# One more table by matmul for the last two tiles of a DLRM tower, and groups counted by tile

**Trace summary.** The page is one execution under the profiler, slowest core; times in us unless marked ns, Lnnn a source line. Parts: engine busy times, 40 slices in busy tenths (PEclk is TensorE's granted clock), DMA queues, the critical chain, the costliest instruction groups (busy, mean ns, idle before and its releaser), DMA issues.

```text
span 374.7 us, 9263 instructions
## 1 busy us (share of the span) xinstructions
PE 345.0 (92%) x3768; PEld 300.4 (80%) x3768; DVE 214.9 (57%) x460; ACT 108.3 (29%) x200; POOL 267.0 (71%) x272
## 2 busy tenths in 40 slices
PE   3888898889999999999999999998899999998986
PEld 2666676678887889999888889987888889987875
DVE  2989996532598992422399982322099992322100
ACT  2566722222221212333312113323211212232321
POOL 5777877777777777777777777777777777777300
PEclk9999999999999999999999999999899999999999
DMA  7999716465668312454556312555447512444420
GB/s 190 256 268 259 205 42 180 106 146 126 149 143 174 79 49 51 98 132 114 137 128 176 96 50 58 107 129 123 119 105 163 132 49 56 91 101 97 83 40 21
DMA packets 71138, 45.24 MB, mean 121 GB/s; under 512 B 53100, under 2 KB 59628, under 8 KB 71096
## 3 DMA queue, kind: packets, MB, share of 16 engines
q1 hardware_dynamic: 60578, 25.80, 30.3%
q0 software_dynamic: 8448, 17.32, 18.6%
q10 hardware_dynamic: 2070, 1.53, 1.5%
HBM read 38.75 MB, written 5.87 MB: 119 GB/s over the span
## 4 chain that ended last, share of the span: by engine, by line
PE 69%; DMA 7%; DVE 7%; issue 7%; POOL 5%; SPq 2%; ACT 2%; ACTq 1%; POOLq 0%
PE ps_hot L719 16%; PE ps_hot L721 16%; PE ps_tr_h L777 8%; PE ps_hot L764 7%; PE ps_tr_h L748 6%; DVE onehot L527 6%; POOL rows L482 5%; PE ps_dot_h L799 5%; PE ps_dot_h L764 5%; DMA dots<-in_tbl 2%; DMA dots_scratch<-dots 2%; PE ps_hot L737 2%; DMA rows<-in_tbl,cold_ids 1%; PE ps_hot L738 1%; DMA hot_ids<-in_hot_ids 1%
## 5 line engine op out<-in xcount | busy, mean ns | idle before, releaser
L482 POOL DMA_INDIRECT rows<-in_tbl,cold_ids x264 | 266.1, 1008 | 82.3 <-issue 70.7
L527 DVE TENSOR_SCALAR onehot<-hot_ids,row_number 125x512 fp32r<-125x512 int32 x336 | 146.7, 491 | 4.0 <-DMA hot_ids<-in_hot_ids 1.9
L719 PE MATMUL ps_hot<-onehot,table_hi 125*128 125x512 f32 x336 | 134.0, 399 | 14.0 <-DVE onehot L527 13.6
L721 PE MATMUL ps_hot<-onehot,table_lo 125*128 125x512 f32 x336 | 132.8, 395 | 0.0
L719 PEld LDWEIGHTS ps_hot<-onehot,table_hi 125*128 125x128 f32 x336 | 64.2, 191 | 31.9 <-issue 10.7
L721 PEld LDWEIGHTS ps_hot<-onehot,table_lo 125*128 125x128 f32 x336 | 64.2, 191 | 13.1
L543 DVE COPY eT<-ps_tr_h 128x512 f32<-128x512 f32 (+1 forms) x36 | 23.3, 648 | 65.4 <-PE ps_tr_h L748 65.4
L635 ACT COPY eT<-ps_hot 128x512 f32<-128x512 f32 x40 | 26.7, 669 | 105.4 <-PE ps_hot L721 105.4
L777 PE MATMUL ps_tr_h<-zT,w 128*128 128x128 f32 x360 | 49.8, 278 | 1.6 <-issue 1.6
L777 PEld LDWEIGHTS ps_tr_h<-zT,w 128*128 128x128 f32 x360 | 45.0, 193 | 2.3 <-issue 2.2
L748 PE MATMUL ps_tr_h<-ident,rows 128*128 128x128 f32 x264 | 41.5, 279 | 5.6 <-DMA rows<-in_tbl,cold_ids 4.9
(11 more groups left out here) (46 smaller groups left out, 146.1 us busy)
## 6 DMA issues: line engine op xcount, KB each, us to landing
hot_ids<-in_hot_ids SPq DMA_DIRECT2D x40, 256.0 KB, 5.1
dots_scratch<-dots SPq DMA_DIRECT2D x62, 87.8 KB
rows<-in_tbl,cold_ids POOLq DMA_INDIRECT x264, 2.6
zT<-dots_scratch SPq DMA_DIRECT2D x47, 58.5 KB
w<-in_tbl SPq DMA_DIRECT2D x3, 448.0 KB
dots<-in_tbl SPq DMA_DIRECT2D x2, 560.0 KB
dots<-in_tbl SPq DMA_DIRECT2D x2, 448.0 KB
w<-in_tbl SPq DMA_DIRECT2D x1, 560.0 KB
```

What stands on the lines that cost most here:

```text
L482: pool.indirect_dma_start(out=rows[k % NR][:, f, :], out_offset=None, in_=x["cold"][f][:, :], in_offset=bass.IndirectOffsetOnAxis(ap=cold_ ...
L527: dve.tensor_scalar(onehot[:, c % NO, :], hot_ids[h % NI][0:CR, :], row, None, ALU.is_equal).then_inc(onehot_ready, 1)
L719: pe.matmul(ps_hot[h % 2][:, :], table_hi[:, c, :], onehot[:, c % NO, :], start=(c == FROM[h]), stop=False)
L721: pe.matmul(ps_hot[h % 2][:, :], table_lo[:, c, :], onehot[:, c % NO, :], start=False, stop=(c == FROM[h + 1] - 1)).then_inc(onehot_used, 1)
```

**Starting point.**

| what | value |
|---|---|
| median of 3 runs | 377.95 us (377.1 to 379.17) |
| the profiled execution, time | 376.58 us |
| its span | 374.7 us |
| PE busy | 345.0 us (92%) |
| GpSimd busy | 267.0 us (71%) |
| DVE / ACT busy | 214.9 us (57%) / 108.3 us (29%) |
| gathers, L482, 264 of them | mean 1008 ns |
| copies of transposed groups, DVE, L543 | mean 648 ns |

**Reference program.**

```python
e = jnp.stack([tbl_0[ids[:, 0]], ..., tbl_26[ids[:, 26]]], axis=1)   # (2048, 27, 128), float32
z = dot[:, idx]              # dot = einsum('bnd,bmd->bnm', e, e), idx: the 351 pairs i < j
h = jnp.concatenate([z, dense_ctx], axis=1)
h = jnp.maximum(h @ W_top1 + b_top1, 0.0)      # 367 -> 512
h = jnp.maximum(h @ W_top2 + b_top2, 0.0)      # 512 -> 256
y = h @ W_top3                                 # 256 -> 1
```

**Modification.** The list HALVES names the pairs of tiles (supertile, half) whose 11th table is looked up by matmul: the four of the first two supertiles, and now (3, 1), tiles 14 and 15. These two tiles gather 16 rows and not 17. The functions that count gathers, groups and uses of the two transpose banks take the tile as well as the supertile.

```diff
-NHALF = 2
+HALVES = [(0, 0), (0, 1), (1, 0), (1, 1), (3, 1)]
...
+def gathers(n, t):
+    return NC - 1 if (n, t // 2) in HALVES else NC
...
-        def groups(n):
-            return NG if gathered(n) else NGX
+        def groups(n, t):
+            return -(-gathers(n, t) // TG)
...
+        def groups_before(n, t, g):
+            return sum(groups(k // ST, k % ST) for k in range(tile(n, t))) + g
...
         def tr_pair(n, t, g):
-            return (groups(n) * t + g) % 2
+            return groups_before(n, t, g) % 2
...
-                for f in range(NC if gathered(n) else NC - 1):
+                for f in range(gathers(n, t)):
...
-                    if not gathered(n) and t == 1:
+                    if looked_up(n, 1) and t == 1:
                         half_onehots(n, 1, range(NO))
...
-                    if not gathered(n) and t == 1:
+                    if looked_up(n, 1) and t == 1:
                         half_lookup(n, 1, first)
```

More of the change, by code:

```diff
@@ L72 @@
 NGX = (NC - 1) // TG
-PART_ROWS = [TG * BACK, NC - 1 - TG * BACK]
 NR = 3
@@ L101, in within_reach @@
     for k in range(NS * ST):
-        for f in range(NC if k // ST >= NHALF else NC - 1):
+        for f in range(gathers(k // ST, k % ST)):
             begun.setdefault((k, f // TG), step)
@@ L112, in within_reach @@
         for t in range(ST):
-            if n < NHALF and t % 2 == 0:
+            if t % 2 == 0 and (n, t // 2) in HALVES:
                 step += HALF_STEPS
@@ L264, in copy_products, with looked_up, halves_before, landed @@
             return copy(dots[i][0:SC + WN, :, BS * k:BS * k + BS], of)
[L267 to L275, removed]
-        def groups(n):
-            return NG if gathered(n) else NGX
[L281 to L285, removed]
+        def looked_up(n, c):
+            return (n, c) in HALVES
+        def halves_before(n, c):
+            return sum(half < (n, c) for half in HALVES)
+        def landed(n, t, part):
+            return 16 * sum(gathers(m, t) - TG * BACK if part else TG * BACK for m in range(n + 1))
+        def groups(n, t):
+            return -(-gathers(n, t) // TG)
+        def groups_through(n, t, g):
+            return sum(groups(m, t) for m in range(n)) + g + 1
+        def groups_before(n, t, g):
+            return sum(groups(k // ST, k % ST) for k in range(tile(n, t))) + g
         def tr_pair(n, t, g):
-            return (groups(n) * t + g) % 2
+            return groups_before(n, t, g) % 2
         def bank_uses(n, t, g):
-            return ST // 2 * groups_before(n) + (groups(n) * t + g) // 2
+            return groups_before(n, t, g) // 2
         def banks_through(n, t, pair):
-            return ST // 2 * groups_before(n) + (groups(n) * (t + 1) + 1 - pair) // 2
+            return (groups_before(n, t, groups(n, t)) + 1 - pair) // 2
         def hot_uses(n, h):
@@ L322, in halves @@
         def halves(n, c):
-            return NX * (2 * n + c)
+            return NX * halves_before(n, c)
         def behind(n, t, lag):
@@ L328, in dlrm_tower, with group @@
         LAST = [(NS - 1, t) for t in range(ST)]
-        def group(g):
-            return range(TG * g, min(TG * g + TG, NC))
+        def group(n, t, g):
+            return range(TG * g, min(TG * g + TG, gathers(n, t)))
         def load_table(engine, h, part=0):
@@ L424, in supertile @@
                         load_hot_ids(n + 1, t)
-                    if not gathered(n + 1) and t == 2:
+                    if t == 2 and (looked_up(n + 1, 0) or looked_up(n + 1, 1)):
                         wait(half_onehot_ready, halves(n, 2))
@@ L471, in _ @@
                 n0, t0 = (k - NR) // ST, (k - NR) % ST
-                for f in range(NC if gathered(n) else NC - 1):
+                for f in range(gathers(n, t)):
                     g = f // TG
-                    if f % TG == 0 and n0 >= 0 and g < groups(n0):
-                        pool.wait_ge(transposed[t0], groups_through(n0, g))
+                    if f % TG == 0 and n0 >= 0 and g < groups(n0, t0):
+                        pool.wait_ge(transposed[t0], groups_through(n0, t0, g))
                     if f % TG == 0 and reach[k, g][0] > chunks_done:
@@ L497, in half_onehots @@
             def half_onehots(n, c, pairs):
-                dve.wait_ge(half_ids_ready, 16 * (n + 1))
+                dve.wait_ge(half_ids_ready, 16 * len({m for m, _ in HALVES if m <= n}))
                 for j in pairs:
-                    if c == 0 and j < NO:
+                    if j < NO and (c == 0 or not looked_up(n, 0)):
                         dve.wait_ge(onehot_used, NCH * n + NCH - NO + j + 1)
@@ L514, in supertile @@
                 if not first:
-                    dve.wait_ge(half_onehot_used, halves(min(n, NHALF), 0))
+                    dve.wait_ge(half_onehot_used, halves(n, 0))
                 for h in range(NH):
@@ L530, in supertile @@
                     split_low(NH)
-                if not gathered(n):
+                if looked_up(n, 0):
                     half_onehots(n, 0, range(NX // 2))
@@ L534, in supertile @@
                     i = t % 2
-                    for g in range(groups(n)):
+                    for g in range(groups(n, t)):
                         if tr_pair(n, t, g) == 1:
-                            f = group(g)
-                            dve.wait_ge(transposed[t], groups_through(n, g))
+                            f = group(n, t, g)
+                            dve.wait_ge(transposed[t], groups_through(n, t, g))
                             if not (first and t == 0):
@@ L621, in transposed_out @@
             def transposed_out(n, t, g, first):
-                f = group(g)
-                act.wait_ge(transposed[t], groups_through(n, g))
+                f = group(n, t, g)
+                act.wait_ge(transposed[t], groups_through(n, t, g))
                 if not (first and t == 0):
@@ L645, in supertile @@
                     end = final and t == ST - 1
-                    own = [g for g in range(groups(n)) if tr_pair(n, t, g) == 0]
+                    own = [g for g in range(groups(n, t)) if tr_pair(n, t, g) == 0]
                     for g in own:
@@ L743, in transposes @@
                     part = g // BACK
-                    pe.wait_ge(rows_ready[t][part], landed(n, part))
+                    pe.wait_ge(rows_ready[t][part], landed(n, t, part))
                 pair = tr_pair(n, t, g)
                 pe.wait_ge(tr_read[pair], bank_uses(n, t, g))
-                for f in group(g):
+                for f in group(n, t, g):
                     last = pe.transpose(ps_tr[pair][:, f - TG * g, :], rows[tile(n, t) % NR][:, f, :], ident[:, :])
@@ L755, in products @@
                         pe.wait_ge(hot_read[pair], hot_uses(n + 1, pair))
-                    if not gathered(n):
-                        pe.wait_ge(half_read, 2 * n + t // 2 + 1)
+                    if looked_up(n, t // 2):
+                        pe.wait_ge(half_read, halves_before(n, t // 2) + 1)
                 for k in (2 * q, 2 * q + 1):
@@ L838, in supertile @@
                         transposes(n, t, g)
-                    if not gathered(n) and not (first and t <= LAG1):
+                    if looked_up(n, t // 2) and not (first and t <= LAG1 or end):
                         layer1(*behind(n, t, LAG1), M1 - 1)
```

**Effect.** Change in run time: -0.49%.

The changed kernel takes 376.41 us (median of 22 runs) beside 378.21 us for the kernel before on the same chip: ratio 0.9951, 95% interval 0.9929 to 0.9973, so 1.0 to 2.7 us faster. Measured once more beside the experiments, the ratio was 0.9942 (0.9913 to 0.9972).

A forecast was written before the change was run, and what follows sets the result against it. TensorE was taken to bound the last supertile; +2.39 - 0.11 - 0.35 - 1.79 = +0.14 us, less 0.2 to 0.4, gave net -0.1 to -0.3 us. Forecast 377.8 us, 8 in 10 between 376.5 and 379.2.

The forecast's parts named there:

- TensorE bounds the last supertile: In the last supertile, from the lookups' end at 311 us to tile 14's products, TensorE is idle 0.35 us in all.
- the lookup costs 2.39 us, all on its path: After tile 13, the added lookup of 20 matmuls on 256 columns holds TensorE 2.39 us, as in an earlier supertile.
- Tile 14 gives back 0.46 us: In tile 14, one transpose fewer, about 0.11 us, and a 0.35 us wait covered by the later start.
- The wait of 1.79 us ahead of tile 15 goes whole: Ahead of tile 15's first transpose, 1.79 us goes: its first twelve rows come about 1.25 us earlier, TensorE arrives later.
- tile 15 begins 0.14 us later: At tile 15, the sum so far: +2.39 - 0.11 - 0.35 - 1.79 = +0.14 us.
- 0.2 to 0.4 us for the last rows' wait and the copy on VectorE: In tile 15, the 0.40 us wait goes and the fourth group's copy leaves ScalarE for VectorE: 0.2 to 0.4 us.
- The last stores have slack of 2 us or more: Tile 14's chain of dense layers and the last stores have some 2 us or more of slack.
- The stated other side: Gathers don't get earlier in step, the lookup's 2.39 us only partly covered: up to 380.3 us; 0.07 for over 0.5% slower.

**Why the prediction was wrong.**

The main cause of the gain is GpSimd's stream of gathers. It runs without a gap from 3.85 to 350 us, 0.94 + 0.30 us for each gather in the last tiles, and before the change it, not TensorE, set the start of the last tile, tile 15. The change takes two gathers out of it and pays with 2.51 us of TensorE's time, which mostly falls into TensorE's wait. With the lookup added and the two gathers left in, the kernel took 377.73 us beside 377.29 (ratio 1.0012, interval 0.9984 to 1.004), so none of the gain of the change (ratios 0.9951 and 0.9942) was left. With the extra lookup made for tiles 10 and 11 instead, and tiles 14 and 15 left as they were, it took 375.9 us beside 377.29 (0.9963, interval 0.9933 to 0.9993). With two gathers more than before it took 380.27 us beside 378.29 (1.0041, interval 1.0011 to 1.0072).

The Trainium skill, page "Perfetto Trace Analysis", section "DMA Optimizations", describes the case in which descriptor generation is the bottleneck: the issuing engine looks busy with slices, as opposed to actual DMA time. The trace agrees: the gathers' slices on GpSimd follow each other at 0.30 us, while the 16 DMA engines are busy 18.6% of the span with this queue before the change.

Point by point:

- TensorE bounds the last supertile, and the lookup costs 2.39 us, all on its path. The size is right; it took 2.51 us. But with the two gathers taken out and the lookup left out as well, the kernel was no faster than with the lookup (376.62 us beside 377.29, ratio 0.9983), so TensorE alone didn't set the end.
- Tile 14 gives back 0.46 us, by a shorter fifth group and a covered wait. Right in kind, too small. From its first transpose to its second half of products tile 14 took 332.42 to 341.83 us before (9.41) and 333.59 to 342.24 after (8.65), 0.76 us less.
- **The wait of 1.79 us ahead of tile 15 goes whole, and is all that can come back there, so that tile 15 begins 0.14 us later. This is the step that failed, by its size.** The wait does go, and counted from the 257th gather tile 15 begins 0.98 us earlier (344.06 less 339.94, against 345.52 less 340.42). In a second profile of the changed kernel it begins 0.29 us later, after a stretch at a granted clock near 0.50 (below). The 257th gather is counted from because it lies near the stream's end, so that the stream's own spread drops out. The 1.79 us is a remainder, the stream's position less TensorE's, read from one execution in which TensorE had lost time at tile 11. A second profile of the same work, the changed code with the list of the kernel before, shows 2.84 us with tile 15 beginning at the same 345.52 us.
- 0.2 to 0.4 us for the last rows' wait and the copy on VectorE. Right: from tile 15's first transpose to its first product 7.73 us before, 7.38 after (7.37 in a second profile of the changed kernel).
- The last stores have slack of 2 us or more. No profile of the changed kernel shows a new wait for them, but the last layers wait for the stored products before the change as well as after (0.98 us before, 0.86 and 0.76 after), so the last tile's have none.
- The stated other side, a lookup only partly covered and up to 380.3 us, didn't come.

With the second profile's numbers the sum would have been: lookup +2.51; tile 14 8.65 less 9.59 (331.19 to 340.78), -0.94; wait at tile 15 -2.84; together -1.27, of which the rows allow 1.25 (one gather earlier). With -0.31 in tile 15 (7.38 less 7.69) that makes an estimate of -1.6 us, inside the measured 1.0 to 2.7. The prediction said -0.1 to -0.3 us, and its range ended at 376.5 us; 376.41 lies just outside.

Why TensorE was late in the first profile: at tile 11 it waited 2.19 us for rows, and about the end of that wait the granted clock fell to half, 1.2 of 2.4 GHz. TensorE's timeline in the kernel before:

```profile
263.64 1.11 PE L748 MATMUL ps_tr_h<-ident,rows 128*128 128x128 f32 x4 [2.19 <-DMA rows<-in_tbl,cold_ids]
...
272.96 0.47 PE L719 MATMUL ps_hot<-onehot,table_hi 125*128 125x512 f32 x1 [0.34 <-DVE onehot L527]
```

Time by stretch (its length, then the busy us of PE, PEld, DVE, ACT and POOL, then the granted clock, DMA share and GB/s), in that profile and then in the second profile of the same work:

```profile
260.00:264.00 4.00, 1.81 (x16) 1.62 (x15) 0.69 (x1) 0.30 (x1) 3.09 (x4) 0.94 0.74 142
264.00:266.00 2.00, 2.00 (x11) 2.00 (x10) 0.00 (x0) 0.59 (x1) 1.39 (x3) 0.50 0.41 104
266.00:268.00 2.00, 2.00 (x16) 2.00 (x15) 0.29 (x1) 0.00 (x0) 1.67 (x2) 0.76 0.72 193
```

```profile
264.00:266.00 2.00, 1.98 (x18) 1.98 (x19) 0.29 (x1) 0.59 (x1) 1.39 (x3) 1.00 0.39 112
```

From the end of that wait to the next lookup it took 9.32 us in the first profile (263.64 to 272.96) and 7.74 us in the second (264.02 to 271.76), where the wait was 2.36 us. These 1.58 us cost the kernel before nothing, as tile 15 had to wait for the stream in any case; they only made the wait there look small.

What stays open is the exact size. In the two profiles of the changed kernel the last layers begin 24.87 and 26.05 us after the 257th gather, against 26.63 and 25.99 with the work of before. The second of the changed kernel had a granted clock of 0.53 and 0.62 from 266 to 270 us, after the wait of 2.57 us at tile 11, without a wait at tile 15 to absorb it.

The clock may also be part of the gain. Each execution's mean granted clock is on record. It was 0.995 or more in 24 of 36 executions of the changed kernel and in 9 of 12 with the extra lookup made for tiles 10 and 11 instead; in their profiles tile 15 waits 0.58 us or not at all. It was so in 17 of the 52 executions of the kernel before that were measured beside the experiments, in 5 of 12 with the two gathers put back, in 5 of 12 with the lookup left out and in 4 of 12 with two gathers more; in their profiles tile 15 waits 1.69 us or more. At an equal clock of 0.995 the changed kernel took 376.02 us (median of 6) beside 377.31 (median of 5), so the clock isn't the whole gain. No run separates the two.

This bears on the kernel with the lookup left out and the gathers reduced, which gave only 0.9983 (0.996 to 1.0006), less gain than the change itself, though the intervals overlap (0.9929 to 0.9973). In the profiles, leaving the lookup out brings tile 15's start only 0.43 us forward (3.69 us after the 257th gather, not 4.12), and the wait of 1.69 us stays. Whether the clock accounts for the rest isn't shown.

**What to carry to other kernels.**

Where two engines run near their limits side by side, the wait between them is a remainder, and it changes from execution to execution. Ask which of the two positions is fixed: here the gathers' stream without gaps, whose end moves by 1.25 us with each gather, and the kernel's time moves with it (380.27 us beside 378.29 with two gathers more). A busy share doesn't answer this: GpSimd's was 71%. Size such a change by what it does to the stream and to the other engine's work, take the end that comes later, and read the wait from more than one profile before a forecast rests on it.

**What the hardware showed that was not expected.**

After one wait of a little over 2 us the granted clock fell to about 0.50, and after another of about the same length it didn't: it fell after 2.19 and 2.57 us at tile 11 (in a profile of the kernel before and one of the changed kernel), and not after 2.36 us at tile 11 and 2.84 us at tile 15 (both in the second profile of the work of before). The Trainium skill, page "TensorE: Matmul & The Clock Gate", section "Part 1: The HAM clock gate (the "warmup" mystery)", says that the clock is set by how busy TensorE has been and has two states. The rows agree, with 0.50 and 1.00 granted; the values between are means over 2 us or more. After the 4.63 us wait at tile 15 in the kernel with two more gathers it fell as well. In that profile the last layers begin 29.62 us after the 257th gather, 3.0 to 3.6 us later than with the work of before, more than the 2.5 us of two gathers; over all its executions the kernel lost less, some 1.6 us (ratio 1.0041). The columns are those of the stretches above:

```profile
347.00:349.00 2.00, 2.00 (x12) 2.00 (x13) 0.69 (x1) 0.00 (x0) 1.39 (x3) 0.60 0.66 131
349.00:351.00 2.00, 2.00 (x12) 2.00 (x11) 0.00 (x0) 0.59 (x1) 1.70 (x2) 0.54 0.26 68
```

In the lookups, while VectorE makes the one-hots, a gather can also take longer. GpSimd's timeline of the kernel before, in the last supertile's lookups, with VectorE's row for the one-hots ahead of it:

```profile
299.58 10.46 DVE L527 TENSOR_SCALAR onehot<-hot_ids,row_number 125x512 fp32r<-125x512 int32 x23
...
306.27 1.25 POOL L482 DMA_INDIRECT rows<-in_tbl,cold_ids  x1 [0.30 <-issue]
307.83 0.97 POOL L482 DMA_INDIRECT rows<-in_tbl,cold_ids  x1 [0.30 <-PE ps_hot L721]
```

From one start to the next are 1.56 us here, against 1.25 in the tiles.
